# All low parts on VectorE, a second table taken in full precision, five load buffers, and gathers paced by semaphores

## The chip, the cores and the metric

One Trainium2 chip, all 8 cores. Each core computes 256 of the 2048 rows of the batch, with no communication. The metric is the device time of the slowest core in microseconds (us). A core has TensorE (PE), VectorE (DVE), ScalarE (ACT), GpSimd (POOL) and SyncE (SP, here an issuer of DMAs).

## The reference

A recommendation tower. 26 tables are looked up by id, and with a dense row they give 27 vectors of 128 numbers for each sample. All pairs of them are multiplied, and the 351 products and the dense row go through three layers:

```python
e = jnp.stack([tbl_f[ids[:, f]] for f in range(26)], axis=1)         # 2048 x 26 x 128
all_emb = jnp.concatenate([bottom[:, None, :], e], axis=1)           # 27 features
gram = jnp.einsum('bfd,bgd->bfg', all_emb, all_emb)
h = jnp.concatenate([gram[:, TRIU_I, TRIU_J], bottom], axis=1)       # 351 + 128
h = jnp.maximum(h @ W_top1 + b_top1, 0.0)                            # 479 -> 512
h = jnp.maximum(h @ W_top2 + b_top2, 0.0)                            # 512 -> 256
y = h @ W_top3
```

Ten tables have 1000 rows, seven 1250, eight 12500 and one 125000.

## The kernel before

13 small tables (the ten of 1000 rows, three of those of 1250) are read whole into the core, and a row is picked by a matmul with a one-hot matrix. The other 13 are gathered: GpSimd issues 26 indirect DMAs (`gather(q)`, 128 rows each) in the order q = 0 to 25.

The small tables come in seven units, two tables each, the last with one. A table of 1000 rows is 8 blocks of 128 rows (VK = 8), one of 1250 rows is 10 blocks. Tables are numbered n = 0 to 12, units u = 0 to 6; tables 10, 11 and 12 (units 5 and 6) have 10 blocks. For each unit

- SP loads it into `stage`, which has three unit buffers (`STAGES`); from unit 3 on the load waits on `table_used`, until the unit three before it has been used by TensorE, and everything behind it in SP's queue waits with it;
- ScalarE spreads the ids (`make_ids_rel`), rounds the table to fp32r (`make_hi`), and later moves the picked rows from PSUM to `XT` (`move_onehot`);
- VectorE makes the one-hot columns, one instruction for each block (`make_onehot`, L495), into a ring of `RING` = 24 blocks, and the low part of a table, that is table minus high part (`make_lo`, L484);
- TensorE multiplies (`onehot_products`, L330): for a table with parts, two fp32r products for each block, high and low. Table 0 is direct: `DIRECT` = 1 means that it is multiplied as plain fp32, with no parts. An fp32 product stands as two records in the trace, an fp32r one as one.

Of the 12 low parts GpSimd makes five, those of tables 3, 5, 7, 9 and 11 (`LO_BEFORE`, L289), each placed ahead of a gather in its queue: table 3 before gather 10, 5 before 14, 7 before 18, 9 before 22, and 11 behind the last gather and behind the copy of the dense row into `XT` (L297). `HIS` = 4 and `LOS` = 3 buffers hold the parts.

The gathered rows are seven groups: 0, 1, 2 (gathers 0 to 11) and 3 (gathers 12 and 13, one table for all 256 samples) for the first 128 samples, 4, 5, 6 (gathers 14 to 25) for the second 128. TensorE transposes a group (`transpose_rows`, L345), ScalarE moves it (`move_rows`, L608). `ROWS_AFTER` says behind which unit's products a group stands.

Then come 17 sets of pair products (`gram_products`, L370: sets 0 to 7 are the first 128 samples, 8 to 16 the second), emptied by VectorE and ScalarE (`take_blocks`), with the dense row's part of layer 1 (`bottom_of_layer_1`, L383) between set 7 and set 8. Set 0 waits for all one-hot units and for groups 0 to 3, set 8 for all groups. The layers of the first half lie among the last sets, those of the second half behind them. Each engine runs its own list in the order in which the code has it; a wait holds all that is behind it on that engine.

## Time and profile before

| | us |
|---|---|
| median of 3 runs | 97.64 (97.38 to 98.19) |
| the profiled execution | 98.72 |
| its spans, cores 0 to 7 | 95.8, 95.4, 93.6, 95.8, 94.1, 96.3, 97.2, 93.9 |
| busy on core 6: PE, DVE, ACT, POOL | 76.9, 59.6, 45.4, 44.9 |
| pair products begin on core 6 | 64.07 |

The span is from a core's first to its last instruction; 1.5 us of the profiled execution lie outside the span of its slowest core. Where no core is named, a time is that of core 6, counted from the start of its span. PEclk is the granted clock of TensorE as a share of 2.4 GHz.

### The profile page before, as it was taken

How to read it: one execution, taken by the hardware profiler on the slowest of the kernel's cores; microseconds unless marked ns; L12 is line 12 of the kernel's file. 1: busy time of each engine (PE TensorE's matmuls, PEld its weight loads, DVE VectorE, ACT ScalarE, POOL GpSimd, SP SyncE). 2: the span in 40 equal slices, each digit the busy share in tenths (PEclk: the TensorE clock that was granted, in tenths of full speed). 3: DMA queues.
4: the chain of work that ended last, by engine and by line, in shares of the span. 5: the costliest groups of instructions: out<-in, count | busy, mean ns of one | idle time of the engine just before them, and what ended most of it. 6: DMA issues, size and time to landing. Idle time of an engine off the chain costs nothing.

```text
span 97.2 us, 1421 instructions; the slowest of 8 cores (93.6 to 97.2 us)
## 1 busy us (share of the span) xinstructions
PE 76.9 (79%) x497; PEld 70.2 (72%) x497; DVE 59.6 (61%) x123; ACT 45.4 (47%) x87; POOL 44.9 (46%) x37
## 2 busy tenths in 40 slices
PE   3467999449999957917990399979999899877992
PEld 4326888349799847907980499969999799765980
DVE  0365529999699699149999910016679583581221
ACT  3342275915573960099670004376765772651120
POOL 6277877987997898799789500000000000000000
PEclk9999999965557999995799655999999999999999
DMA  1999994484195198489960000000000000000000
GB/s 23 129 290 396 315 320 144 54 332 160 54 280 179 34 256 279 102 276 248 309 233 32 0 0 0 0 0 0 0 0 0 7 0 0 0 0 7 0 0 0
DMA packets 3384, 10.83 MB, mean 111 GB/s; under 512 B 905, under 2 KB 1162, under 8 KB 3122
## 3 DMA queue, kind: packets, MB, share of 16 engines
q1 hardware_dynamic: 2530, 9.00, 29.6%
q0 software_dynamic: 832, 1.71, 7.1%
q8 instruction: 4, 0.07, 0.3%
q10 hardware_dynamic: 16, 0.05, 0.2%
q14 instruction: 2, 0.02, 0.0%
HBM read 10.74 MB, written 0.00 MB: 111 GB/s over the span
## 4 chain that ended last, share of the span: by engine, by line
POOL 39%; PE 32%; issue 14%; ACT 5%; DVE 3%; DMA 2%; POOLq 2%; ACTq 0%
POOL rows L282 28%; PE ps_gram L370 13%; POOL table_lo L289 11%; PE ps_onehot L330 8%; DMA index<-indices 2%; POOLq L130 2%; PE ps_onehot L414 2%; PE ps_h L414 2%; DVE pairs L517 2%; ACT gram L616 2%; PE ps_h L425 2%; ACT gram L615 1%; PE ps_h L408 1%; PE ps_onehot L439 1%; PE ps_onehot L408 1%
## 5 line engine op out<-in xcount | busy, mean ns | idle before, releaser
L330 PE MATMUL ps_onehot<-onehot,table_hi 128*128 128x256 f32 x102 | 32.5, 343 | 11.3 <-POOL table_lo L289 8.7
L282 POOL DMA_INDIRECT rows<-table,index x26 | 30.4, 1171 | 8.9 <-issue 7.0
L330 PEld LDWEIGHTS ps_onehot<-onehot,table_hi 128*128 128x128 f32 x102 | 24.6, 241 | 12.3 <-issue 9.4
L330 PE MATMUL ps_onehot<-onehot,table_lo 128*128 128x256 f32 x102 | 30.8, 327 | 0.0
L495 DVE TENSOR_SCALAR onehot<-ids_rel 128x512 fp32r<-128x512 f32 (+1 forms) x60 | 29.1, 554 | 1.6 <-ACT ids_rel L594 1.6
L330 PEld LDWEIGHTS ps_onehot<-onehot,table_lo 128*128 128x128 f32 x102 | 24.6, 241 | 0.0
L602 ACT CAST table_hi<-stage 128x1024 fp32r<-128x1024 f32 (+1 forms) x12 | 13.3, 1105 | 19.2 <-DMA stage<-small 18.0
L484 DVE TENSOR_TENSOR table_lo<-stage,table_hi 128x1024 fp32r<-128x1024 f32 (+1 forms) x7 | 12.9, 1842 | 9.0 <-ACT table_hi L602 7.3
L370 PE MATMUL ps_gram<-XT 128*128 128x104 f32 x128 | 16.1, 277 | 1.4 <-ACT gram L616 0.8
L370 PEld LDWEIGHTS ps_gram<-XT 128*128 128x128 f32 x128 | 15.1, 191 | 2.3 <-issue 2.1
L505 DVE COPY gram<-ps_gram 32x104 f32<-32x104 f32 (+1 forms) x17 | 5.3, 315 | 14.0 <-PE ps_gram L370 13.8
L605 ACT COPY XT<-ps_onehot 128x512 f32<-128x512 f32 (+1 forms) x7 | 7.0, 1005 | 11.6 <-PE ps_onehot L330 11.6
L289 POOL TENSOR_TENSOR table_lo<-stage,table_hi 128x1024 fp32r<-128x1024 f32 (+1 forms) x5 | 12.3, 2467 | 0.1
L615 ACT COPY gram<-ps_gram 32x104 f32<-32x104 f32 (+1 forms) x17 | 5.4, 319 | 5.9 <-PE ps_gram L370 4.6
L330 PE MATMUL ps_onehot<-onehot,stage 128*128 128x256 f32 x16 | 6.3, 582 | 1.5 <-DMA stage<-small 1.5
L608 ACT COPY XT<-ps_rows 128x512 f32<-128x512 f32 (+1 forms) x7 | 7.3, 1077 | 0.0
L330 PEld LDWEIGHTS ps_onehot<-onehot,stage 128*128 128x128 f32 x16 | 4.8, 310 | 3.3 <-DVE onehot L495 2.2
L506 DVE COPY gram<-ps_gram 32x104 f32<-32x104 f32 (+1 forms) x17 | 5.4, 319 | 0.2
L616 ACT COPY gram<-ps_gram 32x104 f32<-32x104 f32 (+1 forms) x17 | 5.4, 320 | 0.2
L345 PE MATMUL ps_rows<-ident,rows 128*128 128x128 f32 x26 | 4.8, 322 | 0.0
L345 PEld LDWEIGHTS ps_rows<-ident,rows 128*128 128x128 f32 x26 | 3.5, 164 | 0.7 <-issue 0.7
L425 PE MATMUL ps_h<-h,w_sb 128*128 128x128 f32 x32 | 3.9, 276 | 0.0
(49 smaller groups left out, 53.4 us busy)
## 6 DMA issues: line engine op xcount, KB each, us to landing
stage<-small SPq DMA_DIRECT2D x4, 1024.0 KB, 10.1
stage<-small SPq DMA_DIRECT2D x1, 1280.0 KB, 8.8
stage<-small SPq DMA_DIRECT2D x2, 512.0 KB, 6.7
w_sb<-w SPq DMA_DIRECT2D x1, 1024.0 KB, 10.0
stage<-small SPq DMA_DIRECT2D x1, 640.0 KB, 6.1
w_sb<-w SPq DMA_DIRECT2D x1, 512.0 KB, 10.9
rows<-table,index POOLq DMA_INDIRECT x26, 4.1
bottom<-bottom_t SPq DMA_DIRECT2D x1, 128.0 KB, 11.7
```

Of the source, the lines that this page charges most:

```text
L282: nc.gpsimd.indirect_dma_start(rows[:, q, :], None, tables[GATHERS[q][1]], bass.IndirectOffsetOnAxis(ap=index[:, q:q + 1], axis=0)).then_i ...
L289: nc.gpsimd.tensor_tensor(*lo_views(n), ALU.subtract).wait_op(hi_made, n - DIRECT + 1, GE).then_inc(lo_made[1], 1)
L330: last = nc.tensor.matmul(ps_onehot[u % 2][:, i * B:(i + 1) * B], part[:, k * D:(k + 1) * D], onehot[:, column_at(u, k) % RING, i, :].bitc ...
L345: last = nc.tensor.transpose(ps_rows[n % 2][:, i * 128:(i + 1) * 128], rows[:, gather + i, :], ident[:, :])
L370: last = nc.tensor.matmul(ps_gram[v % 2][:, i * S * GW:(i + 1) * S * GW], four.rearrange("p s f -> p (s f)"), four[:, :, 1:F], start=True, ...
L484: nc.vector.tensor_tensor(*lo_views(n), ALU.subtract).wait_op(hi_made, n - DIRECT + 1, GE).then_inc(lo_made[0], 1)
L495: columns_of_k = nc.vector.tensor_scalar(onehot[:, number % RING, 0:size, :], ids_rel[:, u % IDS, 0:size, :], float(k), None, ALU.is_equal)
L602: nc.scalar.copy(table_hi[:, n % HIS, 0:VK[n] * D], staged(n)).wait_op(loaded, 16, GE).then_inc(hi_made, 1)
L605: nc.scalar.copy(*onehot_views(u)).wait_op(table_used, last_of(u), GE).then_inc(onehot_moved, 1)
L608: nc.scalar.copy(*rows_views(n)).wait_op(rows_full[n % 2], n // 2 + 1, GE).then_inc(rows_moved[n % 2], 1)
L615: nc.scalar.copy(*blocks[0]).wait_op(gram_full, v + 1, GE)
L616: nc.scalar.copy(*blocks[1]).then_inc(gram_moved[v % 2], 1)
```

## The change

- `DIRECT` = 2: table 1 is multiplied as plain fp32 too and has no parts.
- All 11 low parts are made on VectorE, those of a unit right behind its one-hot columns. GpSimd has gathers only. The copy of the dense row into `XT` goes to ScalarE, behind unit 2.
- `stage` is one area. Units 0 to 4 each have a place of their own and are loaded with no wait; units 5 and 6 lie over units 0 and 1 and wait until unit 1 has been used. To make room, `RING` falls from 24 to 18 blocks.
- Gathers wait: gather q (1 to 20) until 29q/21 pairs of one-hot columns have been made (`onehot_made`, 30 in all; L497 counts one for every two blocks), gathers 21 to 25 until 1 to 5 sets of pair products are done (`gram_full`).
- Groups 0 and 1 are transposed behind units 0 and 1, group 2 behind unit 3, group 3 behind unit 4, group 4 behind unit 6, group 5 behind set 2 and group 6 behind set 6.
- ScalarE's list changes with it: the high parts of unit 2 before its loop, then for each unit the ids first and both high parts behind them.

```diff
@@ -31,10 +31,15 @@
 NGT = len(GATHERED)
 
 
-DIRECT = 1
-HIS, LOS, STAGES, IDS = 4, 3, 3, 4
-
-RING = 24
+DIRECT = 2
+HIS, LOS, IDS = 4, 3, 4
+
+RING = 18
+
+
+STAGE = 5 * 2 * VK[0] * D
+UNIT_AT = [sum(len(v) * VK[v[0]] for v in UNITS[0 if u < 5 else 5:u]) * D for u in range(NU)]
+USED_BEFORE = {5: 1, 6: 1}
 
 
 PLACES = [0] + [t + 1 for t in ONEHOT + GATHERED]
@@ -58,10 +63,12 @@
            for i in range(size)]
 
 
-ROWS_AFTER = {1: [0], 2: [1], 3: [2], 4: [3, 4], 5: [5], 6: [6]}
-LO_BEFORE = {10: [3], 14: [5], 18: [7], 22: [9], 26: [11]}
-LO_BY_POOL = [n for tables in LO_BEFORE.values() for n in tables]
-LO_BY_VECTOR = [n for n in range(DIRECT, NO) if n not in LO_BY_POOL]
+ROWS_AFTER = {0: [0], 1: [1], 3: [2], 4: [3], 6: [4]}
+ROWS_AFTER_SET = {2: [5], 6: [6]}
+
+
+ONEHOTS_BEFORE = {q: q * 29 // 21 for q in range(1, 21)}
+SETS_BEFORE = {q: q - 20 for q in range(21, NG)}
 
 
 PACKS = [(1, 4), (5, 4)] + [(g, 3) for g in range(9, F, 3)]
@@ -142,7 +149,7 @@
         ids_int = sb("ids_int", [NU + 1, 2 * B + NU * 128], i32)
         ids = sb("ids", [NU + 1, 2 * B + NU * 128], fp32r)
         ids_rel = sb("ids_rel", [128, IDS, 2, B])
-        stage = sb("stage", [128, STAGES, 2, MAX_K * D])
+        stage = sb("stage", [128, STAGE])
         table_hi = sb("table_hi", [128, HIS, MAX_K * D], fp32r)
         table_lo = sb("table_lo", [128, LOS, MAX_K * D], fp32r)
         onehot = sb("onehot", [128, RING, 2, B], fp32r)
@@ -193,7 +200,7 @@
         zeros_set = sem("zeros_set")
         onehot_made = sem("onehot_made")
         hi_made = sem("hi_made")
-        lo_made = [sem(f"lo_made_{e}") for e in ("vector", "gpsimd")]
+        lo_made = sem("lo_made")
         table_used = sem("table_used")
         onehot_moved = sem("onehot_moved")
         rows_full = [sem(f"rows_full{i}") for i in range(2)]
@@ -214,10 +221,12 @@
         y_made = sem("y_made")
         out_done = sem("out_done")
 
+        def unit_view(u):
+
+            return stage[:, UNIT_AT[u]:UNIT_AT[u] + len(UNITS[u]) * VK[UNITS[u][0]] * D].rearrange("p (i r) -> p i r", i=len(UNITS[u]))
+
         def staged(n):
-
-            u, i = n // 2, n % 2
-            return stage[:, u % STAGES, i, 0:VK[n] * D]
+            return unit_view(n // 2)[:, n % 2, :]
 
         def onehot_views(u):
 
@@ -254,11 +263,10 @@
         @block.sync
         def _(sp):
             def load_unit(u):
-                if u >= STAGES:
-
-                    sp.wait_ge(table_used, last_of(u - STAGES))
-                size = len(UNITS[u])
-                sp.dma_start(stage[:, u % STAGES, 0:size, 0:VK[UNITS[u][0]] * D], small[u]).then_inc(unit_ready[u], 16)
+                if u in USED_BEFORE:
+
+                    sp.wait_ge(table_used, last_of(USED_BEFORE[u]))
+                sp.dma_start(unit_view(u), small[u]).then_inc(unit_ready[u], 16)
 
             sp.dma_start(index[:, :], indices).then_inc(index_ready, 16)
             sp.dma_start(staged(0), small[0][:, 0, :]).then_inc(unit_ready[0], 16)
@@ -266,8 +274,10 @@
             load_unit(1)
             sp.dma_start(ident[:, :], identity).then_inc(ident_ready, 16)
             load_unit(2)
+            load_unit(3)
             sp.dma_start(bottom[:, :], bottom_t).then_inc(bottom_ready, 16)
-            for u in range(3, NU):
+            load_unit(4)
+            for u in range(5, NU):
                 load_unit(u)
             sp.dma_start(cols[:, :], columns).then_inc(columns_ready, 16)
             sp.dma_start(w1_sb[:, :, :], w1).then_inc(w1_ready, 16)
@@ -282,23 +292,14 @@
                 nc.gpsimd.indirect_dma_start(rows[:, q, :], None, tables[GATHERS[q][1]], bass.IndirectOffsetOnAxis(
                     ap=index[:, q:q + 1], axis=0)).then_inc(rows_ready[GATHERS[q][0]], 16)
 
-            def make_lo(n):
-                if n - LOS >= DIRECT:
-
-                    pool.wait_ge(table_used, n - LOS + 1)
-                nc.gpsimd.tensor_tensor(*lo_views(n), ALU.subtract).wait_op(hi_made, n - DIRECT + 1, GE).then_inc(lo_made[1], 1)
-
             nc.gpsimd.memset(XT[:, :, F:], 0.0).then_inc(padding_set, 1)
             pool.wait_ge(index_ready, 16)
             for q in range(NG):
-                for n in LO_BEFORE.get(q, []):
-                    make_lo(n)
+                if q in ONEHOTS_BEFORE:
+                    pool.wait_ge(onehot_made, ONEHOTS_BEFORE[q])
+                if q in SETS_BEFORE:
+                    pool.wait_ge(gram_full, SETS_BEFORE[q])
                 gather(q)
-            nc.gpsimd.tensor_copy(XT[:, :, 0].rearrange("p (t j s) -> p t s j", s=S, j=J),
-                                  bottom[:, :].rearrange("p (t s j) -> p t s j", s=S, j=J)).wait_op(
-                bottom_ready, 16, GE).then_inc(bottom_moved, 1)
-            for n in LO_BEFORE.get(NG, []):
-                make_lo(n)
 
         @block.tensor
         def _(pe):
@@ -317,13 +318,10 @@
                     pe.wait_ge(onehot_moved, u - 1)
                 for i, n in enumerate(UNITS[u]):
                     if n < DIRECT:
-                        pe.wait_ge(unit_ready[0], 16)
+                        pe.wait_ge(second_ready if n == 1 else unit_ready[0], 16)
                         parts, dt = [staged(n)], fp32
                     else:
-                        if n in LO_BY_POOL:
-                            pe.wait_ge(lo_made[1], LO_BY_POOL.index(n) + 1)
-                        else:
-                            pe.wait_ge(lo_made[0], LO_BY_VECTOR.index(n) + 1)
+                        pe.wait_ge(lo_made, n - DIRECT + 1)
                         parts, dt = [table_hi[:, n % HIS, :], table_lo[:, n % LOS, :]], fp32r
                     for k in range(VK[n]):
                         for part in parts:
@@ -454,6 +452,8 @@
                     transpose_rows(n)
             for v in range(8):
                 gram_products(v)
+                for n in ROWS_AFTER_SET.get(v, []):
+                    transpose_rows(n)
             bottom_of_layer_1(0)
             for v in range(8, 13):
                 gram_products(v)
@@ -481,7 +481,7 @@
                 if n - LOS >= DIRECT:
 
                     dve.wait_ge(table_used, n - LOS + 1)
-                nc.vector.tensor_tensor(*lo_views(n), ALU.subtract).wait_op(hi_made, n - DIRECT + 1, GE).then_inc(lo_made[0], 1)
+                nc.vector.tensor_tensor(*lo_views(n), ALU.subtract).wait_op(hi_made, n - DIRECT + 1, GE).then_inc(lo_made, 1)
 
             def make_onehot(u):
                 dve.wait_ge(ids_rel_made, u + 1)
@@ -556,8 +556,8 @@
 
             for u in range(NU):
                 make_onehot(u)
-                for n in ([1] if u == 0 else []) + [2 * u + 2, 2 * u + 3]:
-                    if n in LO_BY_VECTOR:
+                for n in UNITS[u]:
+                    if n >= DIRECT:
                         make_lo(n)
             for v in range(8):
                 take_blocks(v)
@@ -598,8 +598,7 @@
                 if n - HIS >= DIRECT:
 
                     act.wait_ge(table_used, n - HIS + 1)
-                loaded = second_ready if n == 1 else unit_ready[n // 2]
-                nc.scalar.copy(table_hi[:, n % HIS, 0:VK[n] * D], staged(n)).wait_op(loaded, 16, GE).then_inc(hi_made, 1)
+                nc.scalar.copy(table_hi[:, n % HIS, 0:VK[n] * D], staged(n)).wait_op(unit_ready[n // 2], 16, GE).then_inc(hi_made, 1)
 
             def move_onehot(u):
                 nc.scalar.copy(*onehot_views(u)).wait_op(table_used, last_of(u), GE).then_inc(onehot_moved, 1)
@@ -648,24 +647,28 @@
                 nc.scalar.activation(h2[:, t, 1, :], ps_h2[1][:, 0:TILE], ACT.Relu, bias=b2[:, 1:2]).wait_op(
                     h2_full, t * C2 + 2, GE).then_inc(h2_made[1], 1)
 
-            make_ids_rel(0)
-            make_ids_rel(1)
-            make_hi(1)
-            make_hi(2)
-            make_ids_rel(2)
-            make_hi(3)
+            for u in range(3):
+                make_ids_rel(u)
+                if u > 0:
+                    make_hi(2 * u)
+                    make_hi(2 * u + 1)
             for u in range(NU):
-                if 2 * u + 4 < NO:
-                    make_hi(2 * u + 4)
                 if u + 3 < NU:
                     make_ids_rel(u + 3)
-                if 2 * u + 5 < NO:
-                    make_hi(2 * u + 5)
+                for n in range(2 * u + 4, min(2 * u + 6, NO)):
+                    if u > 0:
+                        make_hi(n)
                 move_onehot(u)
+                if u == 2:
+                    nc.scalar.copy(XT[:, :, 0].rearrange("p (t j s) -> p t s j", s=S, j=J),
+                                   bottom[:, :].rearrange("p (t s j) -> p t s j", s=S, j=J)).wait_op(
+                        bottom_ready, 16, GE).then_inc(bottom_moved, 1)
                 for n in ROWS_AFTER.get(u, []):
                     move_rows(n)
             for v in range(9):
                 take_blocks(v)
+                for n in ROWS_AFTER_SET.get(v, []):
+                    move_rows(n)
             make_packs(0)
             for v in range(9, 13):
                 take_blocks(v)
```

## Rows read from the trace of the kernel before

**Rows 1.** Chain that ended last, core 6: start, us, what.

```profile
54.91 4.61 PE ps_onehot L330 x20
...
64.07 7.91 PE ps_gram L370 x64
...
80.46 0.89 PE ps_h L414 x8
```

**Rows 2.** Timeline of GpSimd, core 6: start, us, instruction.

```profile
9.78 0.94 POOL L282 DMA_INDIRECT rows<-table,index  x1 [0.30 <-issue]
...
17.72 2.36 POOL L289 TENSOR_TENSOR table_lo<-stage,table_hi 128x1024 fp32r<-128x1024 f32 x1
...
44.46 2.03 POOL L282 DMA_INDIRECT rows<-table,index  x1 [0.16 <-issue]
...
51.90 2.87 POOL L289 TENSOR_TENSOR table_lo<-stage,table_hi 128x1280 fp32r<-128x1280 f32 x1
```

**Rows 3.** Waits of core 6: us in total, times, longest.

```profile
ACT table_hi L602 <- DMA stage<-small: 18.0, 6, 5.8
...
PE ps_onehot L330 <- POOL table_lo L289: 8.7, 3, 4.0
```

**Rows 4.** Timeline of VectorE, core 6.

```profile
5.81 2.85 DVE L495 TENSOR_SCALAR onehot<-ids_rel 128x512 fp32r<-128x512 f32 x8 [1.64 <-ACT ids_rel L594]
...
15.07 5.64 DVE L495 TENSOR_SCALAR onehot<-ids_rel 128x512 fp32r<-128x512 f32 x8
20.64 1.21 DVE L484 TENSOR_TENSOR table_lo<-stage,table_hi 128x1024 fp32r<-128x1024 f32 x1
...
25.51 3.42 DVE L484 TENSOR_TENSOR table_lo<-stage,table_hi 128x1024 fp32r<-128x1024 f32 x1 [0.88 <-PE ps_onehot L330]
...
49.04 1.48 DVE L484 TENSOR_TENSOR table_lo<-stage,table_hi 128x1280 fp32r<-128x1280 f32 x1
50.44 5.69 DVE L495 TENSOR_SCALAR onehot<-ids_rel 128x256 fp32r<-128x256 f32 x10
```

**Rows 5.** Core 6, 20 to 30 us: busy PE, PEld, DVE, ACT, POOL; PEclk; DMA.

```profile
20.00:30.00 10.00, 9.23 (x40) 8.57 (x41) 9.12 (x16) 4.46 (x5) 8.52 (x7) 0.50 0.65 226
```

**Rows 6.** Timeline of TensorE, core 6.

```profile
7.83 6.33 PE L330 MATMUL ps_onehot<-onehot,stage 128*128 128x256 f32 x16 [1.47 <-DMA stage<-small]
...
62.92 0.60 PE L345 MATMUL ps_rows<-ident,rows 128*128 128x128 f32 x4
```

**Rows 7.** Weight loads of direct table 0, core 3: ns min/median/max, first and last start.

```profile
L330 PEld LDWEIGHTS ps_onehot<-onehot,stage x16: 190/337/338, 9.3 to 15.0; 128*128 128x128 f32 x16
```

**Rows 8.** Chain that ended last, core 3.

```profile
59.26 2.40 PE ps_onehot L330 x20
```

**Rows 9.** Timeline of ScalarE, core 6.

```profile
12.80 1.04 ACT L602 CAST table_hi<-stage 128x1024 fp32r<-128x1024 f32 x1 [2.53 <-DMA stage<-small]
...
16.29 1.06 ACT L602 CAST table_hi<-stage 128x1024 fp32r<-128x1024 f32 x1 [1.01 <-DMA stage<-small]
```

**Rows 10.** The page's DMA issues: KB each, median us to landing (unit 5).

```profile
stage<-small SPq DMA_DIRECT2D x1, 1280.0 KB, 8.8
```

**Rows 11.** Gathers of core 6, issue to landing: all, then those from 44 us.

```profile
DMA to landing us min/median/max: 2.6/4.1/8.6
...
DMA to landing us min/median/max: 3.3/3.9/5.6
```

**Rows 12.** Timeline of TensorE behind set 7, core 6.

```profile
72.72 3.13 PE L370 MATMUL ps_gram<-XT 128*128 128x104 f32 x24
```

**Rows 13.** Core 2 by stretches: us, PE busy (instructions), PEclk, DMA share, GB/s.

```profile
34.00:35.00 1.00, 0.00 (x0) 1.00 1.12 461
...
37.00:38.00 1.00, 1.00 (x7) 0.50 0.23 66
...
42.00:43.00 1.00, 0.00 (x0) 1.00 1.30 281
43.00:44.00 1.00, 0.21 (x2) 1.00 0.64 136
```

## Prediction

> **What bounds the kernel now.** I read the chain of waits from its end to find where the stage before the layers stops. On core 6 the pair products begin at 64.07 and run without a gap for 7.91 us. Ahead of them TensorE starts the table 11, the second of unit 5, only at 54.91 [rows 1]. What it waited for is GpSimd's last subtraction, which began at 51.90 and took 2.87, as it stood behind all 26 gathers [rows 2]. So GpSimd's list sets the end of the one-hot stage. The waits view says the same: three times TensorE waited for a low part from GpSimd, 8.7 us in all. ScalarE waited 18.0 us for table loads [rows 3].
>
> The second thing to see is what such a subtraction does to VectorE. Eight columns take 2.85 us when GpSimd only gathers (5.81), but 5.64 at 15.07, across the subtraction at 17.72 of 2.36 us; a low part takes 1.21 at 20.64 and 3.42 at 25.51, beside the next subtraction. The ten columns of 256 from 50.44 take 5.69, with 2.87 of subtraction in them [rows 2, 4]. Each GpSimd subtraction costs VectorE its own length, more than the 1.21 us of making the low part itself. Third, TensorE ran at 1.2 GHz from 20 to 30 us, granted clock 0.50 [rows 5], after a wait.
>
> **The change, as a schedule.** I lay the new order of each engine out on core 6 with durations of the trace, and take the end.
>
> *Second direct table.* Table 0 starts at 7.83 and takes 6.33 with the tail of its last product, whose successor can start at 13.8 [rows 6]. That is slow: its weight loads took 337 ns for the most part and 190 at the end, on core 3 as on core 6 [rows 7]. Table 1 follows at the full clock. Four fp32 products of 128 columns take 0.89, so one of 256 takes 0.44 and eight 3.55 [rows 1]; the bounds are 3.0 (half of table 0's 6.0) and 6.0 (all of it slow). In parts it would be 16 of the 20 products that take 2.40, 1.92 us [rows 8]. TensorE pays 1.6, ScalarE and VectorE save 1.0 and 1.2. Unit 0 ends at 17.4.
>
> *Loads.* Unit 1 arrived at 12.80, unit 2 at 16.29, 3.5 us for 1 MB [rows 9]. With places of their own, units 3 and 4 land near 20 and 23, and their high parts are not needed before 23. Units 5 and 6 are issued when unit 1 is used, at 22; even unit 5's landing time of 8.8 us [rows 10] gives 31, and the first need is at 31.5. I cost them at nothing; the cover is thin for unit 5 alone. Queued behind that wait are the weights, now 17 us earlier than before, so no loss.
>
> *Smaller ring.* With 18 blocks, unit u's columns beyond the first two need unit u-2 used; for unit 6 the last two blocks lie over unit 5, and table 12's low part stands behind them in VectorE's list.
>
> *VectorE's list* from 17.4: six columns 2.14, two low parts 2.42, so tables 4 and 5 at 20.8 and 22.0. Units 3 and 4 cost 2.85 + 2.42 = 5.27 each: ready at 27.2 and 32.5. Unit 5: ten columns 3.56 (a column is 2.85/8), low parts of 1.48 each: table 10 at 37.5, table 11 at 39.0 [rows 4]. Eight blocks of unit 6, each (5.69 - 2.87)/10 = 0.28, to 41.3.
>
> *TensorE's list.* Ids and four transposes 0.9 between units (0.60 for the four with their tail [rows 6], and I take as much again, less the overlap, for the ids). Unit 1: 18.3 to 22.1. Unit 2: 23.0 to 26.9. Unit 3: 27.1 to 31.0. Unit 4 behind group 2: 31.5 to 35.3. It then waits for table 10's low part until 37.5, and with two tables of 2.40 ends at 42.3. Only now VectorE may make the last two blocks (0.56) and the low part (1.48): TensorE waits until 44.4, a wait that the ring of 24 does not have. Unit 6 ends at 46.8, group 4's transposes at 47.3, pair products begin at 47.4 instead of 64.07: 16.7 us earlier. VectorE is the bound from 17 to 39.
>
> *Waits on columns.* GpSimd waits, with only gathers queued behind. Gather 7 needs pair 9, at 17.0; landing takes 4.1 in the median and 8.6 at most [rows 11], so group 1 is there between 21 and 26, where TensorE asks at 22.5. A late one costs up to 3, and the 1.7 us of idle time before table 10 take up part of that; I take none. The dense row's copy, 0.6 on ScalarE, lies in its idle time.
>
> *Waits on sets.* Set 0 ends 0.99 after 47.4. Gather 21 is issued then, at 48.4; late gathers took 3.3 to 5.6, median 3.9, with loads beside them [rows 11]; I take the low end, 3.5, as the loads are over. It lands at 51.9. TensorE stands at group 5's transposes from 50.4: it waits 1.5, transposes 0.5, and ends set 6 at 56.4. Gather 25 waits for set 4, at 54.4, lands at 57.9: 1.5 of waiting again, 0.5, set 7 to 59.4, the dense part 0.9. Set 8 begins at 60.3; before it was at 72.72 [rows 12]. ScalarE's two moves of 1.1 us hide in the stalls. Of the 16.7 gained, 4.3 go back. With 97.2 - 72.72 = 24.5 to the end, the span is 84.8.
>
> *Other cores and the clock.* Core 3 began its first table at 9.3 [rows 7], 1.5 later than core 6; nothing in the chain takes that up: 86.3. And TensorE now idles four times for 1.5 to 2.1 us. Core 2 shows both outcomes: 2.4 us of idle time around 34 was followed by half clock for some 4 us, while some 1.9 us at 42 to 43.8 left it at full [rows 13]. A fall of 4 us costs 2. Bounds: 0 (none falls) and 5 (ten microseconds, as on core 6 [rows 5]). On the slowest of eight cores I take one fall, 2: span 88.3. With the 1.5 outside it is 89.8 against 98.72 of the profiled execution; scaled to the median (97.64/98.72) 88.8, I say 89.
>
> **Rivals.**
>
> *Late gathers, 95.5.* The last five gathers are issued one at a time, each on TensorE's progress. If the two awaited ones need 6.4 us (near the upper end of 3.3 to 5.6 and the 8.6 at most), each stall is 2.9 longer, and idle times of 4.4 drop the clock as well: 89.8 + 5.8 + 1 gives 96.6, 95.5 scaled. For it: a gather instruction took 0.94 early and 2.03 beside VectorE [rows 2]. Against: no loads run by then. The Trainium skill has a rule that speaks for this rival: "SBUF — State Buffer", section "SBUF: two separate sides", says that GpSimd can't write the descriptors of its DMAs while VectorE runs an instruction in a two-port mode, and its next section gives 620 ns growing to about 3100 for one such case; an estimate from those figures puts 2.5 us on each awaited gather, 5 in all, in place of the 5.8 here. By that rule the more VectorE has to do, the later the gathers; this trace agrees in part, with 2.03 against 0.94 for the instruction. What VectorE runs when the last five are issued are copies out of PSUM, so I leave its chance small.
>
> *The blocking is not GpSimd's subtraction, 103, the slower side.* If VectorE's 5.64 and 3.42 came from the gathers around them, those still lie in every unit, and one block of 2.4 us in each of units 1 to 6 adds 14.4 to a list that is now the bound: 104.2, 103 scaled. From four blocks on (9.6 us against a gain of 8.9) nothing is left of the gain. For it: gathers stretch beside VectorE too. Against: columns at 5.81, with gathers running all along, took 2.85.
>
> *Loads still late, no change, 97.* If unit 5 lands 9 us later than reckoned (eight cores now load five units with no pause), the high parts wait as before. For it: 18.0 us of such waits. Against: most of them came from the wait for a buffer, not from a slow transfer.
>
> *No fall, and the first tables on every core as early as on core 6, 85.4.* That is 84.8 and 1.5, scaled. For it: core 2's clock at 43 us. Against: the spread of the first loads, 1.5 us between cores 6 and 3, is not touched by the change.
>
> **How the numbers follow.** The forecast's case has 0.78, late gathers 0.07, the quick case 0.08, the slower one 0.04, late loads 0.03. Within its case the forecast runs from 86 (no fall gives 86.8, the second direct table at its lower bound 0.5 less) to 93.5 (a fall of ten microseconds, 4.7 instead of 2, and gathers 1 us later each), which leaves out the quick case, most of the late one and the two last: 0.2.  A measurement of this kernel can tell about 1%. Faster by over 1%: 0.93; within 1%: 0.03; slower: 0.04.
>
> **What would show it.** Pair products near 47 to 50; no VectorE column set above 3 us for eight; ScalarE's waits for loads below 6 us in all; TensorE idle about 1.7 before table 10, about 2.1 before table 12, and twice about 1.5 behind sets 2 and 6. The prediction fails if VectorE's instructions stay long beside gathers, or if gathers land over 6 us after issue among the pair products.

## The result, and the profile after

The changed kernel takes 101.78 us (median of 10, 99.91 to 103.77) where the kernel before takes 98.3 (10, 97.38 to 99.14): ratio 1.022, 95% interval 1.013 to 1.031. It is slower, and I had said 89.0, 86.0 to 93.5. A ratio, here and in the table below, leaves out executions over 1.5% above the fastest of their kernel, and those in which one die ran longer at a lower clock, and so part of what long cores cost; by the medians it is 1.035 here. The profiled execution took 94.24 us, and it is the odd one out: its longest core spans 92.7 us, while each of the 11 other executions has one to four cores at 97.0 to 102.2 us beside others mostly at 86 to 91. So the profile of the changed kernel shows its schedule when little goes wrong, and what goes wrong must be sought in another execution.

First the schedule with little disturbance, on core 6, as in the rows of before. VectorE's timeline (start, us, instruction):

```profile
16.45 2.77 DVE L495 TENSOR_SCALAR onehot<-ids_rel 128x512 fp32r<-128x512 f32 x8
20.22 2.36 DVE L484 TENSOR_TENSOR table_lo<-stage,table_hi 128x1024 fp32r<-128x1024 f32 x2 [1.00 <-ACT table_hi L601]
22.50 2.88 DVE L495 TENSOR_SCALAR onehot<-ids_rel 128x512 fp32r<-128x512 f32 x8
25.30 1.20 DVE L484 TENSOR_TENSOR table_lo<-stage,table_hi 128x1024 fp32r<-128x1024 f32 x1
```

Eight columns never take 5.64 any more, nor a low part 3.42 [rows 4]: with GpSimd's subtractions gone VectorE is free of them. TensorE's timeline, idle time before an instruction in brackets:

```profile
6.76 9.91 PE L328 MATMUL ps_onehot<-onehot,stage 128*128 128x256 f32 x32 [0.41 <-DMA stage<-small]
...
25.49 0.66 PE L343 MATMUL ps_rows<-ident,rows 128*128 128x128 f32 x4 [2.55 <-DMA rows<-table,index]
...
48.19 0.36 PE L328 MATMUL ps_onehot<-onehot,table_hi 128*128 128x256 f32 x1 [2.15 <-DVE table_lo L484]
...
51.81 3.06 PE L368 MATMUL ps_gram<-XT 128*128 128x104 f32 x24 [0.55 <-ACT XT L604]
56.19 0.66 PE L343 MATMUL ps_rows<-ident,rows 128*128 128x128 f32 x4 [1.32 <-DMA rows<-table,index]
...
62.21 0.66 PE L343 MATMUL ps_rows<-ident,rows 128*128 128x128 f32 x4 [1.45 <-DMA rows<-table,index]
...
64.49 1.93 PE L368 MATMUL ps_gram<-XT 128*128 128x104 f32 x16
```

The pair products begin at 51.81 instead of 64.07 [rows 1], and set 8 at 64.49 instead of 72.72 [rows 12]. The span of this core falls from 97.2 to 89.1. In the chain of waits of the same core (start, us, what) the first thing behind GpSimd's column waits is a gather:

```profile
17.98 7.47 DMA rows<-table,index
...
53.69 2.46 DMA rows<-table,index
...
59.76 2.41 DMA rows<-table,index
```

The first of these is gather 7. Its instruction, in GpSimd's timeline of core 6, took twice what it takes alone (0.94):

```profile
17.98 2.06 POOL L292 DMA_INDIRECT rows<-table,index  x1 [3.06 <-DVE onehot L495]
```

It ended at 20.04. VectorE had stopped at 19.22, for a high part that was late, and stood for 1.00 us; the gather ended 0.82 after it stopped.

Now the same kernel in an execution with long cores, the first experiment below. Spans and granted clocks of three cores:

```profile
core 0: 97.9 us, clock 0.930
...
core 3: 95.9 us, clock 0.947
...
core 6: 88.0 us, clock 0.980
```

GpSimd's timeline on core 0:

```profile
13.99 0.94 POOL L292 DMA_INDIRECT rows<-table,index  x1 [0.30 <-issue]
18.45 8.15 POOL L292 DMA_INDIRECT rows<-table,index  x1 [3.51 <-DVE onehot L495]
26.90 0.94 POOL L292 DMA_INDIRECT rows<-table,index  x1 [0.30 <-issue]
```

VectorE's on the same core:

```profile
14.65 2.36 DVE L484 TENSOR_TENSOR table_lo<-stage,table_hi 128x1024 fp32r<-128x1024 f32 x2 [3.21 <-ACT table_hi L601]
...
24.56 1.22 DVE L484 TENSOR_TENSOR table_lo<-stage,table_hi 128x1024 fp32r<-128x1024 f32 x1
38.08 1.23 DVE L484 TENSOR_TENSOR table_lo<-stage,table_hi 128x1024 fp32r<-128x1024 f32 x1 [12.30 <-PE ps_onehot L328]
```

One instruction matters here. Gather 7 is released by a column wait at 18.45, takes 8.15 us where its neighbours take 0.94, and ends at 26.60. VectorE runs without a gap from 14.65 to 25.78. The gather ends 0.82 after VectorE first pauses, as on core 6 of the other execution; only the pause came over 6 us later. I call this the shut-out. In the kernel before no gather instruction took over 2.04 us.

The wait and the stretch of VectorE do not decide it alone. Of the same execution, gather 7 on core 6 and gather 8 on core 1, both released by waits inside a stretch in which VectorE ran on for 6 us and more:

```profile
17.88 1.09 POOL L292 DMA_INDIRECT rows<-table,index  x1 [2.98 <-DVE onehot L495]
```

```profile
20.16 1.85 POOL L292 DMA_INDIRECT rows<-table,index  x1 [2.02 <-DVE onehot L495]
```

The one-hot column running when the first began ended 0.27 us later, the subtraction running when the second began 1.03 us later, and each gather ended 0.82 after that. On cores 3 and 4 gather 8 began 0.18 us into the same subtraction, as on core 1, and took 6.81. What sets the two kinds apart is not in the trace.

What follows from a shut-out is in the waits of core 0 (us in total, times, longest), and in its busy times by stretches (PE, PEld, DVE, ACT, POOL; granted clock; DMA share; GB/s):

```profile
PE ps_rows L343 <- DMA rows<-table,index: 15.3, 4, 10.7
...
DVE table_lo L484 <- PE ps_onehot L328: 12.3, 1, 12.3
```

```profile
24.00:38.00 14.00, 4.55 (x22) 4.56 (x23) 1.78 (x3) 3.49 (x5) 7.31 (x6) 0.51 0.84 278
```

TensorE works its list in order, and the transposes of group 1 stand in it ahead of unit 2's products; so one late gather stops TensorE for 10.7 us. VectorE, whose buffers TensorE holds, stands for 12.3, and the granted clock falls to 0.51, which is 1.2 GHz. Between the same times core 1, 88.9 us long, does 12.16 us of TensorE work at clock 1.00.

### The profile page after: what moved, and what is told of

It reads as the page before. It is cut to its first block, busy times and chain, and to the rows that moved or that the text cites. A ratio compares the mean times of both kernels' runs of the same rounds, so it can differ in the third digit from the quotient of the medians.

```text
span 92.7 us, 1443 instructions; the slowest of 8 cores (87.4 to 92.7 us)
## 1 busy us (share of the span) xinstructions
PE 74.6 (81%) x497; PEld 67.6 (73%) x497; DVE 51.5 (56%) x127; ACT 45.2 (49%) x87; POOL 32.5 (35%) x31
## 4 chain that ended last, share of the span: by engine, by line
PE 42%; DMA 27%; DVE 14%; ACT 7%; issue 6%; POOL 1%; POOLq 0%; DVEq 0%; ACTq 0%
DMA rows<-table,index 25%; PE ps_onehot L328 18%; PE ps_gram L368 8%; DVE onehot L495 8%; PE ps_rows L343 4%; DMA ids_int<-ids_rows 2%; PE ps_onehot L412 2%; PE ps_h L412 2%; DVE pairs L517 2%; ACT gram L615 2%; PE ps_h L423 2%; DVE table_lo L484 2%; ACT gram L614 1%; PE ps_h L406 1%; PE ps_onehot L437 1%
## 5 line engine op out<-in xcount | busy, mean ns | idle before, releaser
L328 PE MATMUL ps_onehot<-onehot,table_hi 128*128 128x256 f32 x94 | 27.0, 319 | 2.2 <-DVE table_lo L484 2.2
L328 PE MATMUL ps_onehot<-onehot,table_lo 128*128 128x256 f32 x94 | 26.2, 311 | 0.0
L495 DVE TENSOR_SCALAR onehot<-ids_rel 128x512 fp32r<-128x512 f32 (+1 forms) x60 | 19.9, 403 | 5.4 <-PE ps_onehot L328 3.7
L328 PEld LDWEIGHTS ps_onehot<-onehot,table_hi 128*128 128x128 f32 x94 | 21.0, 223 | 2.6 <-issue 2.6
L328 PEld LDWEIGHTS ps_onehot<-onehot,table_lo 128*128 128x128 f32 x94 | 20.9, 222 | 0.0
L601 ACT CAST table_hi<-stage 128x1024 fp32r<-128x1024 f32 (+1 forms) x11 | 11.9, 1106 | 13.9 <-DMA stage<-small 11.2
L484 DVE TENSOR_TENSOR table_lo<-stage,table_hi 128x1024 fp32r<-128x1024 f32 (+1 forms) x11 | 13.9, 1289 | 6.9 <-PE ps_onehot L328 3.5
L328 PE MATMUL ps_onehot<-onehot,stage 128*128 128x256 f32 x32 | 9.8, 482 | 0.8 <-DMA stage<-small 0.8
L328 PEld LDWEIGHTS ps_onehot<-onehot,stage 128*128 128x128 f32 x32 | 7.9, 251 | 3.0 <-DVE onehot L495 1.5
L423 PEld LDWEIGHTS ps_h<-h,w_sb 128*128 128x128 f32 x32 | 3.7, 192 | 0.0
```

Source lines behind the costliest of these rows:

```text
L328: last = nc.tensor.matmul(ps_onehot[u % 2][:, i * B:(i + 1) * B], part[:, k * D:(k + 1) * D], onehot[:, column_at(u, k) % RING, i, :].bitc ...
L423: product = nc.tensor.matmul(ps_h2[n][:, 0:TILE], w2_sb[:, c, n * 128:(n + 1) * 128], h1[:, c, :], start=(c == 0), stop=(c == C1 - 1))
L484: nc.vector.tensor_tensor(*lo_views(n), ALU.subtract).wait_op(hi_made, n - DIRECT + 1, GE).then_inc(lo_made, 1)
L495: columns_of_k = nc.vector.tensor_scalar(onehot[:, number % RING, 0:size, :], ids_rel[:, u % IDS, 0:size, :], float(k), None, ALU.is_equal)
L601: nc.scalar.copy(table_hi[:, n % HIS, 0:VK[n] * D], staged(n)).wait_op(unit_ready[n // 2], 16, GE).then_inc(hi_made, 1)
```

## The experiments

Each is the changed kernel with the edit shown. Medians are of all executions.

| run | us, median (range, executions) | before | ratio, 95% |
|---|---|---|---|
| e1 unchanged | 100.3 (99.43 to 102.21, 4) | 98.49 | 1.022, 1.015 to 1.030 |
| e2 no set waits | 99.32 (93.84 to 101.62, 11) | 98.49 | |
| e3 no column waits | 102.77 (101.61 to 104.67, 6) | 98.49 | |
| e4 no waits | 106.86 (105.7 to 107.44, 6) | 98.49 | |
| e5 paced loads | 99.73 (97.12 to 102.94, 12) | 98.82 | |
| e6 paced loads, no waits | 106.75 (105.68 to 107.52, 6) | 98.82 | |
| e7 first eight free | 103.1 (101.95 to 104.23, 5) | 98.82 | |
| e8 the same, no set waits | 103.27 (99.45 to 107.25, 12) | 98.82 | 1.015, 1.008 to 1.022 |
| e9 doors | 106.67 (106.03 to 107.19, 5) | 98.56 | 1.091, 1.077 to 1.105 |
| e10 memset behind column waits | 96.6 (91.93 to 101.34, 4) | 98.56 | |
| e11 pauses, no waits | 96.21 (96.1 to 96.3, 4) | 98.56 | 0.982, 0.971 to 0.993 |
| e12 low parts back | 100.54 (100.07 to 101.43, 5) | 98.56 | 1.024, 1.011 to 1.037 |
| e13 memset behind all waits | 92.55 (91.73 to 99.68, 4) | 98.22 | 0.938, 0.928 to 0.949 |
| e14 the same, no set waits | 90.74 (90.37 to 91.12, 4) | 98.22 | 0.924, 0.917 to 0.932 |
| e15 memset ahead of the waits | 101.38 (100.14 to 102.24, 4) | 98.22 | |
| e16 memsets, no waits | 106.38 (101.5 to 107.58, 6) | 98.22 | |
| e17 two groups in flight | 92.62 (91.54 to 96.86, 6) | 98.53 | |
| e18 e14 again | 93.94 (89.92 to 97.87, 7) | 98.53 | 0.921, 0.911 to 0.931 |

**Which waits cost (e1 to e4).** The unchanged kernel; then the two dictionaries of waits emptied one at a time and together.

```diff
-SETS_BEFORE = {q: q - 20 for q in range(21, NG)}            # e2, e4
+SETS_BEFORE = {}
-ONEHOTS_BEFORE = {q: q * 29 // 21 for q in range(1, 21)}    # e3, e4
+ONEHOTS_BEFORE = {}
```

> The changed kernel once more, unedited, to see whether its long cores come back and, with luck, to get one of them into a trace. Of its first twelve executions one had all cores at 87 to 93 us and eleven had one to four cores at 97 to 102. Theory A (gathers released by the pair products arrive late and TensorE's idle time costs it the clock) and theory B (gathers released by columns arrive late beside the table loads) and theory C (neither, the clock falls in the one-hot stage because of the smaller ring's waits) all expect about 101 and long cores of 97 to 102.

> Gathers 21 to 25 no longer wait for sets of pair products; they go out right behind gather 20. Everything else stays. Theory A: the stalls before groups 5 and 6 go (two times 2.4 us on core 3 of the trace of the changed kernel) and with them most falls of the clock; slowest core 85 to 90, about 90 in all. Theory B: only the 4 to 5 us of the two stalls go and the long cores stay, 95 to 98. Theory C: the same, 95 to 98.

> Gathers 1 to 20 no longer wait for one-hot columns; gathers 21 to 25 still wait for the sets. Theory A: the long cores stay, 99 to 102. Theory B: the long cores go, 92 to 94, what the stalls behind the sets leave. Theory C: no change, about 101.

> No gather waits for columns or for sets; GpSimd issues all 26 one behind the other, done by about 40 us. All the rest of the change stays. Theory A: as without the set waits, about 90. Theory B: about 88, the fastest of the four. Theory C: the long cores stay, 95 to 98. If early gathers hold up the table loads, unit 1 and 2 arrive up to 2 us later and this costs 1 to 2.

Without set waits the gain is small: long cores remain, core 2 at 96.0 with gather 7 taking 8.14 us, core 6 at 93.5 with 8.15. So the set-released gathers alone do not make the long cores. Without column waits no gather instruction is long, yet the time is 102.8, and 106.9 with no waits at all. There the long cores are of another kind. Waits of core 1 of e4:

```profile
PEld ps_onehot L328 <- issue: 17.2, 20, 2.3
...
PE ps_onehot L328 <- issue: 11.2, 13, 1.8
```

and its stretch from 30 to 40 us, then that of core 6 of the same execution:

```profile
30.00:40.00 10.00, 3.38 (x8) 2.30 (x8) 0.00 (x0) 0.00 (x0) 7.49 (x8) 0.50 0.29 52
```

```profile
30.00:40.00 10.00, 8.31 (x70) 8.10 (x69) 10.00 (x21) 8.10 (x10) 7.87 (x8) 1.00 0.76 207
```

Core 1 brings 8 matmuls to their start in 10 us where core 6 brings 70. Nothing that the profile shows holds it. It ends at 43.2, 3.8 us after the last gather instruction. I call it the trickle. In all executions of e3 and e4 the long cores are among cores 0 to 3. Removing the waits thus exchanges one trouble for another. The cores of e4 without it span 83.0 to 84.5, which is what the schedule can give.

**The loads (e5, e6).** Units 3 to 6 are loaded only as earlier units are used.

```diff
-USED_BEFORE = {5: 1, 6: 1}
+USED_BEFORE = {3: 0, 4: 1, 5: 2, 6: 3}
```

> The loads wait as they did before: unit 3 until unit 0 has been used, 4 until 1, 5 until 2, 6 until 3. All the waits of the gathers and the rest of the change stay. Theory D (late gathers: a gather issued behind 5 MB of loads that run without a pause lands only when they have drained, as on core 2 without the set waits, where TensorE stood 11.7 us at the transposes of group 1): no stall at group 1 or 2 above 3 us, no core above 93, 92 to 94 in all. Rival E (the length of a stall comes from the column waits alone, which release gather 7 at 17 to 18 us): the long stalls stay, 99 to 102.

> Loads waiting as before, and no waits in front of any gather. What is left of the change is the low parts on VectorE, the second direct table, the smaller ring and the later places of groups 5 and 6. Theory D: 88 to 91 and no long cores, for the gathers find pauses of the loads. Theory F (with all 26 gathers issued without a pause, TensorE gets its instructions only one at a time, as on cores 1 and 3 without any waits, where for 16 us one product began every 0.7 us or a multiple of it with no semaphore in between; this needs gathers alone): 103 to 107 as without the waits. If it needs the loads as well, no core shows it here.

Cores 1, 3 and 7 of e5 have gather 7 at 8.15 us, core 6 has gather 8 at 10.63, and these are its long cores; e6 trickles. Neither needs the unbroken loads, and theory D falls.

**Where the awaited gather stands (e7, e8).**

```diff
-ONEHOTS_BEFORE = {q: q * 29 // 21 for q in range(1, 21)}
+ONEHOTS_BEFORE = {q: q * 29 // 21 for q in range(8, 21)}
```

> Gathers 1 to 7 (groups 0 and 1) are released at once, those from 8 on wait as in the changed kernel; loads as in the changed kernel. Theory D: group 1 is issued by 14 us in place of 19, ahead of most of the loads, its stall falls below 3 us and the long cores get rare; 94 to 97. Rival E: the same. Theory F: no trickle, as the gathers pause from 14 us on. If group 2 (gathers 8 to 11, released at 17 to 27) is then as late as group 1 was, long cores stay at 97 to 100.

> As the run before, and gathers 21 to 25 do not wait for sets. Theory D: 89 to 93, 4 to 5 less than with the set waits, the fastest of the eight. If the stalls behind sets 2 and 6 are what matters little, within 1 us of the run before.

I had hoped to remove the shut-out by letting gathers 0 to 7 go early. It grew. Gather 8 is now the first awaited one. GpSimd, then VectorE, on core 2 of e7:

```profile
20.97 17.65 POOL L292 DMA_INDIRECT rows<-table,index  x1 [6.21 <-DVE onehot L495]
```

```profile
18.77 2.10 DVE L495 TENSOR_SCALAR onehot<-ids_rel 128x512 fp32r<-128x512 f32 x6 [0.55 <-PE ps_onehot L328]
...
36.32 1.48 DVE L484 TENSOR_TENSOR table_lo<-stage,table_hi 128x1280 fp32r<-128x1280 f32 x1
```

VectorE's stretch ends at 37.80, the gather at 38.62: 0.82 later again. The same six cores have it, at 17.65 or 17.66, that are 98.5 to 100.1 us long; the other two span 87.7 and 88.0. The size of the delay goes with the length of VectorE's stretch, from 6.8 to 17.65 us. In e8 gather 8 takes 17.64 or 17.65 on seven cores and 6.81 on the eighth, and the median of 103.3 misses the 89 to 93 that I expected.

**Doors (e9).** VectorE stands until gathers 7 to 10 are issued.

```diff
                     if k % 2 == 1:
                         columns_of_k.then_inc(onehot_made, 1)
+                        if number // 2 + 1 in DOORS:      # the pairs that release 7 to 10
+                            dve.wait_ge(door, DOORS.index(number // 2 + 1) + 1)
...
                 gather(q)
+                if q in [7, 8, 9, 10]:
+                    nc.gpsimd.memset(pause[:, 0:8], 0.0).then_inc(door, 1)
```

> The changed kernel, but behind the four column pairs that release gathers 7 to 10 VectorE stands until GpSimd has issued that gather (a small memset behind it gives the word). Theory G (a gather that GpSimd begins after a wait, while VectorE runs without a gap, is shut out until VectorE's stretch ends): the four gather instructions take about 1 us each, since VectorE is idle; none of any core is over 3.5 us; no core has the 10 us wait of TensorE at a group's transposes and none is over 93 us; VectorE loses 4 x 1.5 = 6 us in a place where it runs ahead of TensorE, so the kernel's median is 91 to 95 us. Theory H (the long gather instruction has its cause in the DMA queues or the memory, and VectorE's end falls beside it by chance): instructions of 8 us stay and some cores are at 96 to 100; the median stays at 100 to 103.

In time a miss, 106.7 for 91 to 95; as a test the clearest of all. GpSimd on core 3:

```profile
28.32 0.95 POOL L296 DMA_INDIRECT rows<-table,index  x1 [3.91 <-DVE onehot L501]
29.27 0.12 POOL L308 MEMSET pause<- 128x8 f32 x1
31.77 12.70 POOL L296 DMA_INDIRECT rows<-table,index  x1 [2.38 <-DVE onehot L501]
```

The four gathers behind doors take 0.94 or 0.95 each. The next awaited one, gather 11, has no door, and takes 12.70 to 12.71 on all eight cores, ending 0.82 after VectorE's 14.1 us without a gap. I had put the doors where the shut-out used to be, and it went to the first place behind them. The mechanism of theory G holds and H falls: the delay moved with the place of the wait, on all eight cores, and kept its 0.82.

**Something small between wait and gather (e10, e13 to e15).** A memset of 8 elements on GpSimd.

```diff
                 if q in ONEHOTS_BEFORE:
                     pool.wait_ge(onehot_made, ONEHOTS_BEFORE[q])
+                    nc.gpsimd.memset(pause[:, 8 * q:8 * q + 8], 0.0)        # e10
                 if q in SETS_BEFORE:
                     pool.wait_ge(gram_full, SETS_BEFORE[q])
+                if q > 0:                                                  # e13, e14
+                    nc.gpsimd.memset(pause[:, 8 * q:8 * q + 8], 0.0)
```

In e14 and e18 SETS_BEFORE is empty as well; in e15 the memset stands ahead of both waits.

> The changed kernel, with a memset of 8 elements on GpSimd between each column wait and its gather. If what is shut out is whatever GpSimd does first after it has stood (theory G1), the small memset now takes the long time (8 us), or it takes the hand-over and the gather behind it is served as the later ones are, in about 2 us; the two read differently in GpSimd's rows. If it is the gather itself that can't get in (theory G2), gathers of 8 us stay on about two cores and the median stays at 100 to 103 us. Should the memset get in at once and the gather follow in 2 us, the long cores go and the median is 92 to 95 us.

> The changed kernel with a memset of 8 elements on GpSimd between wait and gather for all 25 awaited gathers, the five released by sets too. Theory L (a gather that is GpSimd's first instruction after a wait finds VectorE in possession and is shut out until VectorE's stretch ends; any small compute instruction gets in between two of VectorE's and the gather follows it): no gather over 2.3 us on any core. Theory L with the set-released gathers as the cause of the remaining long cores of the memset kernel (97 and 99.8): no execution with a core over 93, median 92 to 94.5. Rival: those came from something else (a load or a landing), then about half of the executions keep a core at 97 to 100 and the median is 95 to 98.

> The same, with the five waits on sets left out, so that gathers 21 to 25 follow the column-released ones at once. With the waits TensorE stood twice at a group's transposes among the sets, 2.2 to 2.5 us each; without, those stalls go: 4 us less than the kernel with memsets and set waits, 88 to 91 us, if the gathers' instructions stay at 2 us. This would beat both kernels. If the shut-out came back, 97 to 101.

> The same memset of 8 elements, but ahead of the wait instead of behind it: the same instructions, and the gather is again the first thing that GpSimd does after it has stood. Theory L: the shut-out is back, gather instructions of 7 to 18 us on one or more cores of the profiled execution or of others, median 100 to 103, as the changed kernel. Rival T (the memsets only shifted the times): no long gather, median 92 to 97.

GpSimd on core 1 of e10, where VectorE runs from 19.22 to 38.63 without a gap:

```profile
20.77 0.26 POOL L301 MEMSET pause<- 128x8 f32 x1 [1.69 <-DVE onehot L497]
21.45 1.83 POOL L293 DMA_INDIRECT rows<-table,index  x1 [0.42 <-DVE onehot L497]
```

and on core 2 of e15, with the same instructions and the wait between them:

```profile
14.94 0.12 POOL L300 MEMSET pause<- 128x8 f32 x1
18.37 8.15 POOL L293 DMA_INDIRECT rows<-table,index  x1 [3.31 <-DVE onehot L498]
```

The profiled executions of e10, e13 and e14 have no gather over 2.3 us on any core; e15 has the 8.15 on core 2 (span 98.6) and 6.81 on core 6 (94.2), and its median is the changed kernel's. It is the place of the memset, not its time, so rival T falls. Two of e10's four executions still had a core at 97.0 and 99.8, and one of e13's at 98.1 (its ratio of 0.938 leaves that one out). No trace holds one of these cores, so what made them long is not shown; e10's median of 96.6 misses my 92 to 95. e14 takes the set waits away too, and TensorE then finds groups 5 and 6 there. Its timeline on core 6, span 84.0:

```profile
49.44 3.07 PE L371 MATMUL ps_gram<-XT 128*128 128x104 f32 x24 [0.55 <-ACT XT L607]
52.34 0.60 PE L346 MATMUL ps_rows<-ident,rows 128*128 128x128 f32 x4
```

No idle time stands before the transposes, where the changed kernel had 1.32. The pair products begin at 49.44 on this core, where no gather took over 2.2 us, although its first table began 1.5 us later than on core 6 of the changed kernel, which begins them at 51.81.

**Is the cure complete (e18)?** No.

> The kernel with column waits, memsets behind them and no set waits, once more with more rounds. If the shut-out is cured, all executions are at 90 to 92 us, ratio to the kernel before 0.92 to 0.93, and no core is over 93. If a second, rarer cause of a long core exists, as the one execution at 99.7 us of its sister with set waits suggests, one or two executions in ten are at 97 to 101.

One of seven executions came out at 97.87, with two cores over 95. The profiled one has a long gather in spite of the memset, on core 4 (span 91.2):

```profile
20.03 0.59 POOL L304 MEMSET pause<- 128x8 f32 x1 [1.55 <-DVE onehot L498]
20.71 6.78 POOL L293 DMA_INDIRECT rows<-table,index  x1
```

Here the memset itself took 0.59 instead of 0.10 to 0.30, and the gather began right behind it. By the medians of its seven executions e18 takes 0.953 of the kernel before; the 0.921 of the table is of its two fastest. The 11 executions of this version (e14 and e18, on two chips) have a median of 91.26 us, 89.92 to 97.87. It beats both kernels, though not in every execution by as much.

**The low parts alone (e12).** Five low parts go back to GpSimd between the gathers; there are no waits; the load area, the two direct tables, the ring of 18 and the order of the transposes stay.

```diff
+LO_BEFORE = {10: [3], 14: [5], 18: [7], 22: [9], 26: [11]}
...
             for q in range(NG):
+                for n in LO_BEFORE.get(q, []):
+                    make_lo(n)
```

> The changed kernel with five low parts (tables 3, 5, 7, 9, 11) given back to GpSimd between the gathers, as in the kernel before, and no waits of gathers; the load area, the two direct tables, the ring of 18 and the order of the transposes stay. Theory G with P: no long gather and no trickle, since GpSimd's own work spaces the gathers as in the kernel before; every core at 90 to 95 us, the low parts of GpSimd deciding when the last tables can be multiplied (the last of them starts behind the last gather, at about 50 us); median 92 to 96 us. If the load area or the order of the transposes were what costs, it would stay at 100 us or more.

It takes 100.5, slower than the kernel before; I had expected 92 to 96. Eight columns take 5.64 us across a subtraction again (core 3), and TensorE waits 9.7 us for GpSimd's low parts (core 2). The rest of the change is worth nothing without the move of the low parts.

**The trickle (e11, e16, e17).** No waits on columns or sets in any of them.

```diff
+                if q in PAUSES_BEFORE:                     # e11: [10, 14, 18, 22]
+                    for i in range(2):
+                        nc.gpsimd.memset(pause[:, :], 0.0).then_inc(door, 1)    # 128 x 1100
+                if q > 0:                                                  # e16, e17
+                    nc.gpsimd.memset(pause[:, 8 * q:8 * q + 8], 0.0)
+                if group >= 2 and GATHERS[q - 1][0] != group:              # e17, ahead of it
+                    pool.wait_ge(rows_ready[group - 2], 16 * GROUPS[group - 2][1])
```

> No wait of a gather on columns or sets; instead GpSimd does 2.4 us of memsets of its own ahead of gathers 10, 14, 18 and 22, where the kernel before had its subtractions. Theory P (TensorE's trickle on the first die needs gathers issued without pause for over 30 us; pauses such as those of the kernel before are enough to end it): no core over 93 us, TensorE never at one product in 0.73 us, median 86 to 90 us, which would beat both kernels. Theory P' (the pauses must be longer, or what matters is that VectorE gave way): trickling stays on cores 1 and 3 and the median is 100 to 107 us. Theory G is silent about gathers that wait for nothing: none of them should be over 3.5 us.

> No gather waits for columns or sets; a memset of 8 elements stands ahead of each gather from the second on. Gathers then follow each other at 1.4 us and more, as VectorE lets them. Theory P (what makes TensorE trickle on the first die is a queue of gathers with nothing between; a short instruction is enough): no core over 90, median 87 to 90, VectorE's columns at 0.36 us each since no long GpSimd instruction holds it off. Theory P' (the 2.3 us pauses are needed, for the queue of the gathers' transfers to drain): cores 1 and 3 trickle with one product in 0.73 us from about 23 us until the last gather, and the median is 104 to 107.

> No waits of gathers on columns or sets; a memset of 8 elements ahead of each gather, and each group's first gather waits until the group two before has landed, so that at most two groups (8 gathers) are under way. Theory Q (TensorE's trickle needs more gathers under way than that): no trickle, no core over 90, median 87 to 90. Rival R (it is the rate at which gathers are issued, or how long they go on, and not how many are under way): if the landing takes about 4 us the wait hardly ever holds, the gathers end at about 40 us as before, cores of one die trickle, and the median is 104 to 107.

With pauses of 2.3 us there is no trickle: e11's cores are all at 90.8 to 94.6. The median of 96.2 misses my 86 to 90. The pauses cost VectorE their own length; its timeline on core 3, beside a pause of 2.28 us that starts at 25.70:

```profile
24.48 5.19 DVE L504 TENSOR_SCALAR onehot<-ids_rel 128x512 fp32r<-128x512 f32 x8
```

That is 2.3 more than 2.88, and there are four pauses. A memset of 8 elements is no pause: e16 trickles, in all six executions on cores 4 to 7 alone, where e3, e4 and e6 had it on cores 0 to 3. Each of them ran on another chip than e16 did. So the trickle is not tied to one die by its number, but in each run it keeps to one die, and what singles that die out is not shown; the kernel before, run on the same chips, shows no such cores. Cores 5 and 0 of e16, same stretch:

```profile
30.00:40.00 10.00, 1.95 (x5) 1.41 (x6) 0.00 (x0) 0.00 (x0) 7.52 (x15) 0.50 0.20 54
```

```profile
30.00:40.00 10.00, 8.89 (x75) 8.68 (x74) 10.00 (x21) 8.20 (x10) 9.27 (x13) 1.00 0.82 244
```

With at most two groups of gathers under way (e17, 92.6 where I had expected 87 to 90) no core trickles in this stretch, and cores 0 to 3 reach 83.0 to 83.8. Its landing waits bring the shut-out back on four cores, in spite of the memset. GpSimd on core 4:

```profile
29.39 11.28 POOL L293 DMA_INDIRECT rows<-table,index  x1
```

It costs core 0, whose gather 14 took 9.72, nothing that can be seen: a span of 83.4 beside 83.8 on core 1, which has no long gather. On core 4 the last eleven follow it without a break until 54.9, and TensorE again waits for "issue", 6.7 us in the pair products; its span is 90.1. Core 7 has no long gather and still spans 88.1. The cores over 85 are all on the die of cores 4 to 7. So the trickle goes with a long row of gathers without pause, and pacing took away most of it; by what path gathers hold TensorE up stays open.

## Why the prediction was wrong, point by point

*The step that failed* is "Waits on columns". I took the wait for gather 7 as a delay of the landing alone, between 21 and 26 us, and wrote "A late one costs up to 3 [...] I take none". On core 6 of the profiled execution its instruction took 2.06 and it landed at 25.45; TensorE stood 2.55 for it and ran its next sixteen products at 1.2 GHz (granted clock 0.57 from 26 to 30 us), VectorE then stood 3.17 for TensorE, and table 10's low part was ready at 40.9 instead of 37.5. These 3.4 us are most of the 4.4 between 51.81 and my 47.4. The first table had begun at 6.76, 1.07 before my 7.83, which the 0.94 that TensorE stood for group 0's gathers used up again. On a disturbed core the gather instruction itself takes 6.8 to 8.15 us, TensorE stands up to 10.7, the clock halves, and the span is 93 to 102. With eight cores and the slowest counting, a core of the second kind is nearly always there. The doors (12.70 on all cores beside 0.95 behind doors) and the two places of the memset (at most 2.3 beside 8.15) show it; e14, 90.7 us at the median, gives the time that the schedule has with neither shut-out nor set waits.

*The rival that came nearest* was "late gathers", chance 0.07. It had the mechanism and named the Trainium skill's rule, but put it on the five gathers released by sets, at 2.5 to 2.9 each. Those landed in 2.46 and 2.41 us, better than my 3.5, and the stalls of 1.32 and 1.45 are those I forecast at 1.5. That is luck in part: gather 21 began 0.76 after set 0's end (53.69 against 52.93), which I had put at nothing, and this made up for the faster landing. Its reason "what VectorE runs when the last five are issued are copies out of PSUM" was right and should have sent me to the other twenty, which are released while VectorE runs its long lists. Long gapless stretches of VectorE are nothing new: core 0 of the kernel before has one of 17.5 us, and cores of e4 have them of 25, and no gather was long in either. The waits are new, which put GpSimd at rest and then release a gather into such a stretch. e3, e4, e6, e11, e12 and e16, with no waits on columns, have no gather over 2.2 us.

*The size.* I priced a shut-out by 2.03 against 0.94 [rows 2]. The trace of before has no awaited gather beside VectorE, so that was a row of another case. The bound from above was the rest of VectorE's stretch: 7.3 us on core 0 of e1, 16.8 in e7.

*Right:* VectorE's columns and low parts (2.77 to 2.94 and 1.20 for 2.85 and 1.21); the two direct tables, 9.91 us for my 9.6; the wait for the smaller ring, 2.15 for 2.1; the two stalls behind sets 2 and 6, in size; from the first pair product to set 8 12.68 for 12.9, and from there to the end 24.6 for 24.5. The rival of a blocking that stays is refuted by the columns.

*Mis-sized:* ScalarE's waits for loads are 10.5 us on core 6, not under 6, 6.9 of them ahead of its first table. The other 3.6, for unit 2, held VectorE up by the 1.00 that happened to let gather 7 in. TensorE's idle time before table 10 was 0.60, not 1.7, as it came there later.

*The rule.* The Trainium skill, "SBUF — State Buffer", section "SBUF: two separate sides", holds the port that GpSimd and VectorE share for an exclusive lock, taken by whoever starts first for one whole instruction, and says that a DMA from GpSimd's queue waits for its descriptors as long. The traces agree on GpSimd's side of it (a pause of 2.28 us costs VectorE 2.3), and for nearly all gathers: in the twenty traces, some 2280 gathers ended 0.82 us after the end of the VectorE instruction that was running when they began, or of one of the two behind it. They differ for the rest: 46 gathers ended 0.82 after a later one, the third to the thirty-second behind it, where VectorE next failed to follow on at once. That is up to 17.65 us, where one instruction, 0.35 or 1.2 us, was to be expected. All 46 came behind a wait at which GpSimd had stood 1.5 us or more.

## What to carry to other kernels

Ask of each software DMA on GpSimd not only when its wait is met but what VectorE does at that moment; released into a gapless stretch of VectorE after GpSimd has stood, it may get in only when the stretch ends, and whoever consumes it in order pays. It need not happen on every core to cost the whole time, as the slowest of eight counts. A small GpSimd instruction between the wait and the DMA took most of this away here, and fewer waits took the rest of the cost; taking away all waits was worse than any. A transfer that is released by an event, where it used to follow another, is a new case, and no row of the trace of before priced it here.

## What I had not expected of the hardware

- A gather released by a wait inside VectorE's gapless stretch was shut out on some cores, for 2.05 to 17.65 us, and ended 0.81 to 0.83 after VectorE's first pause, even one of under 0.1 us (gather 7 on core 0 of the changed kernel's profiled execution, 3.19 us). On other cores, at the same point, it was not: 1.85 beside 6.81 for gather 8 in e1. Why some and not others, and why one with a memset ahead (6.78) and four in e17 (9.7 to 11.3) were still shut out, stays open.
- A memset of 8 elements mostly got in within 0.3 us where a gather could not for 8.
- Where gathers are issued without pause for 30 us, TensorE on some cores brings 8 matmuls to their start in 10 us (e4) or 5 (e16), with DMA at 52 and 54 GB/s and no semaphore that the profile shows to blame; on cores 0 to 3 in e4, on cores 4 to 7 in e16.
